# Last stage's weights taken apart in layer 3, last rows not stored

## The edit

The last layer loads Wd1 and Wd2 in five pieces of 128x1024 into three buffers `raw`, and VectorE takes one piece apart at the end of each of its steps 3, 5, 7, 9 and 11. The output weights stand in SBUF from before layer 3 on, at the address they had in the last stage; the weights of layer 3 are put at the other end of SBUF, and the other buffers of layer 3 move up. The loops of SyncE and VectorE are unrolled in layer 3. Layer 3 no longer stores its rows to `h_rows`, which nothing reads after it. The output of the squares, which nothing reads, is in bfloat16 in all layers. In the last stage three loads are left, `out_b`, `out_g` and `bd2`, and only GpSimd waits for them.

```diff
+def output_weights(nc, ctx, column):
...
+    w.wd1 = [sb(f"wd1_{n}", [P, KH, MID], F32R) for n in ("hi", "lo")]
+    w.wd2 = [sb(f"wd2_{n}", [P, KM, D], F32R) for n in ("hi", "lo")]
...
-def layer(nc, env, number, weights, h_dram):
+def layer(nc, env, number, weights, h_dram, outputs=None, output_rows=None):
...
+        RAW = 3
+        APART = (3, 5, 7, 9, 11)
...
+        raw = sb("raw", [P, RAW, KH * MID]) if outputs else None
-        unread = sb("unread4", [P, SUB, HID])
+        unread = sb("unread4", [P, SUB, HID], BF16)
...
+            def fetch(i):
+                if i >= RAW:
+                    sp.wait_ge(raw_apart, 2 * (i - RAW) + 2)
+                if i == 0:
+                    sp.dma_start(raw[:, 0, :].rearrange("p (k n) -> p k n", n=MID), output_rows[0].rearrange("(k p) n -> p k n", p=P)).then_inc(raw_in[0], 16)
+                else:
+                    sp.dma_start(raw[:, i % RAW, :], output_rows[1][(i - 1) * P:i * P, :]).then_inc(raw_in[i % RAW], 16)
...
+                if outputs and g == 1:
+                    for i in range(RAW):
+                        fetch(i)
...
+                if outputs and g == 8:
+                    for i in range(RAW, 1 + KM):
+                        fetch(i)
-                if inside(g - 3, T):
+                if not outputs and inside(g - 3, T):
                     sp.wait_ge(h_done.sem, h_done.after(g - 3))
                     sp.dma_start(rows(g - 3), env.rows[:, bass.ds((g - 3) * SUB, SUB), :]).then_inc(h_out, 16)
...
+            def take_apart(i):
+                hi, lo = piece(i)
+                dve.wait_ge(raw_in[i % RAW], i // RAW * 16 + 16)
+                v.tensor_copy(hi, raw[:, i % RAW, :]).then_inc(raw_apart, 1)
+                dve.wait_ge(raw_apart, 2 * i + 1)
+                v.tensor_tensor(lo, raw[:, i % RAW, :], hi.bitcast(F32), ALU.subtract).then_inc(raw_apart, 1)
...
+                if outputs and g in APART:
+                    take_apart(APART.index(g))
...
-            sp.dma_start(x1b[:].rearrange("p s d -> p (s d)")[:, 0:KH * MID], Wd1.rearrange("(k p) n -> p k n", p=P)).then_inc(weights_in, 16)
-            sp.dma_start(x1o[:], Wd2.rearrange("(k p) n -> p k n", p=P)).then_inc(weights_in, 16)
...
-            for to, of in ((x1b[:, 1, :], bd2), (g_b[:], out_g), (bb_b[:], out_b)):
+            for to, of in ((x1o[:, RO - 1, :], bd2), (bb_b[:], out_b), (g_b[:], out_g)):
                 sp.dma_start(to, of.partition_broadcast(P)).then_inc(weights_in, 16)
-            sp.wait_ge(split, WHOLE)
-            sp.wait_ge(bias_done, 1)
...
             pool.wait_ge(bias_done, 1)
-            pool.wait_ge(split, WHOLE)
...
-            pe.wait_ge(split, WHOLE)
...
-            act.wait_ge(weights_in, LOADS)
...
-            dve.wait_ge(weights_in, LOADS)
-
-            parts = ((wd1, x1b[:].rearrange("p s (k n) -> p (s k) n", n=MID)[:, 0:KH, :]), (wd2, x1o[:]))
-            for i, (w, whole) in enumerate(parts):
-                v.tensor_copy(w[0][:], whole).then_inc(split, 1)
-                dve.wait_ge(split, 2 * i + 1)
-                v.tensor_tensor(w[1][:], whole, w[0][:].bitcast(F32), ALU.subtract).then_inc(split, 1)
...
+                    weights = layer_weights(nc, held, i, "left" if i < LAYERS - 1 else "right")
...
+                        outputs = output_weights(nc, tables, column)
+                        layer(nc, env, i, weights, h, outputs, (L1_gnn_Wd1, L1_gnn_Wd2, L1_gnn_bd1))
```

More of the change, by code:

```diff
@@ L1656, in _, with layer_weights @@
                                         ALU.is_equal).then_inc(sel_done.sem, 1)
-def layer_weights(nc, ctx, number):
+def layer_weights(nc, ctx, number, side):
     w = Env()
     def sb(name, shape):
-        return ctx.enter_context(nc.sbuf_tensor(f"weights{number}_{name}", shape, F32))
+        return ctx.enter_context(nc.sbuf_tensor(f"weights{number}_{name}", shape, F32, side=side))
     w.wa = sb("wa", [P, KH, HID])
@@ L1682, in load_weights, with sb @@
         sp.dma_start(to[:], of.partition_broadcast(P)).then_inc(weights_in, 16)
-def layer(nc, env, number, weights, h_dram):
+def output_weights(nc, ctx, column):
+    w = Env()
+    def sb(name, shape, dt=F32):
+        return ctx.enter_context(nc.sbuf_tensor(f"outputs_{name}", shape, dt))
+    w.wd1 = [sb(f"wd1_{n}", [P, KH, MID], F32R) for n in ("hi", "lo")]
+    w.wd2 = [sb(f"wd2_{n}", [P, KM, D], F32R) for n in ("hi", "lo")]
+    w.bd1_col = column[:]
+    return w
+def layer(nc, env, number, weights, h_dram, outputs=None, output_rows=None):
     with ExitStack() as ctx:
@@ L1706, in layer @@
         split = sem("split4")
+        raw_in = [sem(f"raw_in{i}") for i in range(RAW)]
+        column_in = sem("column_in")
+        raw_apart = sem("raw_apart")
         h_in = [sem(f"h4_in{u}") for u in range(R)]
@@ L1724, in layer, with piece @@
         SPLITS = 8
+        def piece(i):
+            if i == 0:
+                return [w[:].rearrange("p k n -> p (k n)") for w in outputs.wd1]
+            return [w[:, i - 1, :] for w in outputs.wd2]
         @block.sync
         def _(sp):
+            def fetch(i):
+                if i >= RAW:
+                    sp.wait_ge(raw_apart, 2 * (i - RAW) + 2)
+                if i == 0:
+                    sp.dma_start(raw[:, 0, :].rearrange("p (k n) -> p k n", n=MID), output_rows[0].rearrange("(k p) n -> p k n", p=P)).then_inc(raw_in[0], 16)
+                else:
+                    sp.dma_start(raw[:, i % RAW, :], output_rows[1][(i - 1) * P:i * P, :]).then_inc(raw_in[i % RAW], 16)
             def rows(g):
@@ L1735, in step @@
                     sp.dma_start(h_row[:, u], rows(g)).then_inc(h_in[u], 16)
-                if inside(g - 3, T):
+                if outputs and g == 1:
+                    for i in range(RAW):
+                        fetch(i)
+                    with nc.allow_non_contiguous_dma("a column of weights"):
+                        sp.dma_start(outputs.bd1_col, output_rows[2].rearrange("(k p) -> p k", p=P)).then_inc(column_in, 16)
+                if outputs and g == 8:
+                    for i in range(RAW, 1 + KM):
+                        fetch(i)
+                if not outputs and inside(g - 3, T):
                     sp.wait_ge(h_done.sem, h_done.after(g - 3))
                     sp.dma_start(rows(g - 3), env.rows[:, bass.ds((g - 3) * SUB, SUB), :]).then_inc(h_out, 16)
-            run(sp, T, R, 3, step)
-            sp.wait_ge(h_out, GROUPS * 16)
+            if outputs:
+                for g in range(T + 3):
+                    step(g, g % R, g // R)
+                sp.wait_ge(column_in, 16)
+            else:
+                run(sp, T, R, 3, step)
+                sp.wait_ge(h_out, GROUPS * 16)
         @block.tensor
@@ L1904, in step, with network_outputs @@
                                            ALU.add).then_inc(h_done.sem, 1)
-            run(dve, T, R, 2, step, last=R)
-def network_outputs(nc, env, Wd1, bd1, Wd2, bd2, out_g, out_b, x1b_dram, out):
+                if outputs and g in APART:
+                    take_apart(APART.index(g))
+            if outputs:
+                for g in range(T + 2):
+                    step(g, g % R, g // R)
+            else:
+                run(dve, T, R, 2, step, last=R)
+def network_outputs(nc, env, weights, bd2, out_g, out_b, x1b_dram, out):
     with ExitStack() as ctx:
@@ L1916, in network_outputs @@
         RB = 2
-        wd1 = [sb(f"wd1_{n}", [P, KH, MID], F32R) for n in ("hi", "lo")]
-        wd2 = [sb(f"wd2_{n}", [P, KM, D], F32R) for n in ("hi", "lo")]
+        wd1, wd2, bd1_col = weights.wd1, weights.wd2, weights.bd1_col
         hT = [sb(f"hT_{n}", [P, 2, 2, KH, PAIR], F32R) for n in ("hi", "lo")]
         dT = [sb(f"dT_{n}", [P, 2, KM, GROUP], F32R) for n in ("hi", "lo")]
-        bd1_col = sb("bd1_col", [P, KM])
         g_b = sb("g_b", [P, D])
@@ L1936, in network_outputs @@
         weights_in = sem("weights_in5")
-        split = sem("split5")
         bias_done = sem("bias_done5")
@@ L1959, in network_outputs @@
         U = 2 * SUB
-        LOADS = 6 * 16
-        WHOLE = 4
+        LOADS = 3 * 16
         def products(out, lhs, rhs, n_k):
@@ L1980, in _ @@
         def _(sp):
-            sp.dma_start(x1b[:].rearrange("p s d -> p (s d)")[:, 0:KH * MID], Wd1.rearrange("(k p) n -> p k n", p=P)).then_inc(weights_in, 16)
-            sp.dma_start(x1o[:], Wd2.rearrange("(k p) n -> p k n", p=P)).then_inc(weights_in, 16)
-            with nc.allow_non_contiguous_dma("a column of weights"):
-                sp.dma_start(bd1_col[:], bd1.rearrange("(k p) -> p k", p=P)).then_inc(weights_in, 16)
-            for to, of in ((x1b[:, 1, :], bd2), (g_b[:], out_g), (bb_b[:], out_b)):
+            for to, of in ((x1o[:, RO - 1, :], bd2), (bb_b[:], out_b), (g_b[:], out_g)):
                 sp.dma_start(to, of.partition_broadcast(P)).then_inc(weights_in, 16)
-            sp.wait_ge(split, WHOLE)
-            sp.wait_ge(bias_done, 1)
             def step(t, u, q):
@@ L2012, in _ @@
```

(15 more changed lines are left out.)

## The program it belongs to

```python
for i in range(N_LAYERS):
    agg = segment_sum(h[src], dst, num_segments=n)
    z = relu((h + agg) @ layer_Wa[i] + layer_ba[i])
    z = z @ layer_Wb[i] + layer_bb[i]
    z = relu(layernorm(z, layer_ng[i], layer_nb[i]))
    h = h + z
delta = relu(h @ Wd1 + bd1) @ Wd2 + bd2        # 256 -> 512 -> 1024
out = layernorm(layernorm(x + delta, out_g, out_b))
```

## Where the time went without the edit

| what | value |
|---|---|
| median of 3 runs | 3513.75 us |
| profiled execution | 3511.69 us, its span 3509.8 us |
| granted TensorE clock, mean | 0.932 |
| TensorE busy | 2897.9 us (83% of the span) |
| VectorE busy | 2139.9 us (61%) |
| ScalarE busy | 1752.5 us (50%) |
| GpSimd busy | 1447.4 us (41%) |
| store of the rows `h_rows<-rows` | 60 of 512 KB |

### Profiler output for the unedited kernel

How to read it: one execution, slowest core, us unless ns; L and a number is a source line. 1 busy time by engine, 2 the same in 40 slices (tenths; PEclk the granted TensorE clock), 3 DMA queues, 4 the chain that set the end, 5 groups by cost and what they waited for, 6 DMA issues and landing times. The chain is left out here.

```text
span 3509.8 us, 58470 instructions
## 1 busy us (share of the span) xinstructions
PE 2897.9 (83%) x17260; PEld 2422.5 (69%) x17260; DVE 2139.9 (61%) x3888; ACT 1752.5 (50%) x3559; POOL 1447.4 (41%) x1521
## 2 busy tenths in 40 slices
PE   0899992335676999999999978967977895999998
PEld 0799981223455999999999856745755664888886
DVE  7466666778663666666666424732752575777777
ACT  0566550012143444444444355744754673777777
POOL 1677507771082222222222373365347332333333
PEclk9999995557698999999999999999999997999999
DMA  0555534431554333333333233433343343444443
GB/s 6 161 158 151 157 119 135 124 113 58 190 162 135 120 120 120 118 118 120 120 120 120 83 103 94 144 117 101 120 133 105 101 138 126 150 150 150 150 150 139
DMA packets 246427, 438.65 MB, mean 125 GB/s; under 512 B 36748, under 2 KB 165558, under 8 KB 246278
## 3 DMA queue, kind: packets, MB, share of 16 engines
q1 hardware_dynamic: 154518, 284.34, 25.0%
q10 hardware_dynamic: 61840, 87.75, 6.8%
q0 software_dynamic: 29920, 64.64, 6.8%
HBM read 279.34 MB, written 157.06 MB: 124 GB/s over the span
## 5 line engine op out<-in xcount | busy, mean ns | idle before, releaser
L1283 POOL TENSOR_TENSOR mid_x_buf<-mid_x_buf,mid_bd_b 128x256 f32<-128x256 f32 x320 | 237.6, 778 | 666.1 <-ACT mid_xn L1400 666.1
L2022 POOL TENSOR_TENSOR post_x1o<-post_x1b,post_bb_b 128x1024 f32<-128x1024 f32 x80 | 192.3, 2404 | 378.0 <-DMA post_x1b<-x1b_rows 378.0
L1625 PE MATMUL sum_bank<-sum_h_src,sum_sel_l 128*128 x1056 | 268.3, 400 | 92.7 <-SPq L1594 62.3
L1605 POOL DMA_INDIRECT sum_h_src<-h_rows,packed x294 | 283.5, 964 | 89.5 <-issue 84.4
L1842 POOL TENSOR_TENSOR layer_z<-layer_z,weights_nb_b 128x256 f32<-128x256 f32 x240 | 171.6, 748 | 339.2 <-DVE layer_z L1886 339.2
L1625 PEld LDWEIGHTS sum_bank<-sum_h_src,sum_sel_l 128*128 128x128 f32 x1056 | 195.6, 195 | 166.6 <-issue 143.0
L1654 DVE TENSOR_TENSOR sum_sel_l<-iota_row,pointers 128x512 f32<-128x512 f32 x132 | 91.1, 694 | 289.2 <-PE sum_bank L1625 278.2
L1515 DVE TENSOR_TENSOR mid_hidT_lo<-mid_hid,mid_hidT_hi 128x256 fp32r<-128x256 f32 x160 | 94.0, 587 | 241.8 <-ACT mid_hidT_hi L1415 241.8
L1752 PE MATMUL layer_a_ps<-layer_zT,weights_wa 128*128 128x512 f32 x480 | 216.4, 594 | 1.3 <-DVE layer_aT_lo L1856 1.3
L577 DVE TENSOR_TENSOR pre_xT_lo<-pre_xT_ps,pre_xT_hi 128x1024 fp32r<-128x1024 f32 x80 | 98.0, 1225 | 162.5 <-ACT pre_xT_hi L512 162.5
L1241 PE MATMUL mid_w_ps<-mid_xnT_hi,inputs_w_hi 128*128 128x256 f32 x1280 | 181.8, 284 | 1.3 <-DVE mid_xnT_lo L1479 1.0
(11 more groups left out here) (275 smaller groups left out, 8137.8 us busy)
## 6 DMA issues: line engine op xcount, KB each, us to landing
x1b_rows<-mid_x_buf ACTq DMA_DIRECT2D x80, 512.0 KB, 3.4
post_x1b<-x1b_rows SPq DMA_DIRECT2D x80, 512.0 KB, 3.4
pre_x_buf<-in_x_dram SPq DMA_DIRECT2D x79, 512.0 KB, 3.7
mid_x_buf<-in_x_dram SPq DMA_DIRECT2D x79, 512.0 KB, 4.5
out_dram<-post_x1o SPq DMA_DIRECT2D x78, 512.0 KB, 2.6
layer_h_row<-h_rows SPq DMA_DIRECT2D x60, 512.0 KB, 4.4
h_rows<-rows SPq DMA_DIRECT2D x60, 512.0 KB
scores_prow<-pair_pointers SPq DMA_DIRECT2D x44, 256.0 KB, 3.5
```

Of the source, the lines that this page charges most:

```text
L1283: ins = nc.gpsimd.tensor_tensor(x_buf[:, s, n:n + HID], x_buf[:, s, n:n + HID], bd2_b[:, n:n + HID], ALU.add)
L1605: pool.indirect_dma_start(out=h_src[:, i, :], out_offset=None, in_=h_dram, in_offset=bass.IndirectOffsetOnAxis(ap=env.packed[:, i, 0:1], a ...
L1625: nc.tensor.matmul(bank[:, bass.ds(tile & (BANKS - 1), 1), 0:HID], sel[:, k // QUAD % R, u, :], h_src[:, bass.ds(item, 1), :], start=False ...
L2022: nc.gpsimd.tensor_tensor(x1o[:, r, :], x1b[:, u % RB, :], bb_b[:], ALU.add).then_inc(x1o_done.sem, 1)
```

## Forecast, written ahead of the run

The prediction took TensorE to set the last stage's time, unable to start before the stage's weights are in. Head 20.8 us plus stores 2.4 minus pieces 6 gave 17 us, from 3513.8 to 3496.5 us, range 3489 to 3507.

## On the chip

Faster: a run takes 0.63% less time than it did.

The changed kernel takes 3493.37 us, the median of 5 runs (3491.51 to 3496.17), beside 3514.38 us for the kernel before in its 5 runs. The ratio is 0.9937, with a 95% interval of 0.9922 to 0.9952. The profiled execution has a span of 3489.8 us instead of 3509.8, so 20.0 us less; it is the fastest of the five (3491.51 us).

A forecast was written before the change was run, and what follows sets the result against it.

The forecast's parts named there:

- Head of the last stage: First transposes to first low half of the rows: without the loads it starts near 3.5 us instead of 24.3, 20.8 less.
- The new chain: Start of the last stage: 1.9 us of transposes, 1.0 us on ScalarE, then VectorE; low half near 3.5 us in.
- The stores of the last rows, no longer made: Between last rows and first transposes: not storing takes some 2.4 of the 3.8 us, an estimate.
- The pieces in layer 3: Five pieces added to VectorE, 1.8 to 1.9 us each; 1.2 us of each passed on, 6 us in all.
- a little more at the next: Layer 3, addition after the one losing 0.8 us: a further small loss, making 1.2 us per piece in all.
- A slower layer 3 or last stage by the moved buffers or the other beat of loads: Strongest way to a slower kernel: 0.3 us lost in each of 80 tiles, giving 3521 us; slower had chance 0.06.
- The half clock between layer 3 and the last stage: After the joint of layer 3 and last stage: half clock stays, since TensorE still idles some 10 us.

## Review

### Why the prediction was right, and where a term was off

The forecast was 3496.5 us, 17 us faster; the median is 3493.37, inside the range of 3489 to 3507, and the span of the profiled execution fell by 20.0 us. The main cause of the measured outcome is that the head of the last stage is gone. Before, VectorE made the first low half of the rows, which TensorE's products need, 24.23 us after the first transposes, behind the loads and the taking apart of the weights; now it makes it after 3.03 us. That gains 21.2 us; all other parts together cost 1.2 us.

- Head of the last stage: 20.8 us forecast, 21.2 measured. The forecast took it as two waits in a row, the loads until 2921.1 us and then the taking apart until 2931.7. With the loads moved into layer 3 but the taking apart done at the layer's end, 9.3 us came back and 11.9 stayed saved, so both parts are shown. The 11.9 us come from loading the weights earlier and from no longer waiting for the three other loads, which landed only 8.6 us after the first transposes; what each of the two is worth no run separates. The new chain was taken as 3.5 us and measured 3.03.
- The stores of the last rows, no longer made: an estimate of 2.4 us, and 3.0 measured. With the stores alone put back the distance from the last rows to the first transposes grew by 3.13 us, and layer 3 went at the same pace. So 3.13 of these 3.97 us are the landing of one store.
- The pieces in layer 3: 6 us forecast, 3.4 measured. This is the term that was off most. The forecast had rightly seen that VectorE is idle for 1.04 us ahead of the addition that frees a product bank, and that of a piece of 1.8 to 1.9 us the rest, 0.8 us, is passed on there; but it then added "a little more at the next" addition and took 1.2 us. No more was lost at the next one: each piece of 1.86 us made its pair of steps longer by 0.70 us in all. With half pieces of 1.06 us nothing was passed on at all. With an operation of 1.27 us more in each piece, 3.13 us in all, the whole addition was passed on, and three of the five pairs of steps were 1.97 us longer than without a piece. The delay was paid once and not again at the next handover. Both costs, 0.70 us of 1.86 and 1.97 of 3.13, leave 1.16 us free, 0.1 more than VectorE's idle time; where that tenth lies was not followed up.
- A slower layer 3 or last stage by the moved buffers or the other beat of loads, the strongest way to a slower kernel: it didn't come. The steps of layer 3 without a piece take 7.44 us as before. In the last stage TensorE's products with Wd2 take 390 and 389 ns as before, and from the first low half to the end it is 578.94 us instead of 578.13. About half of these 0.8 us is there by the first addition of the residual, 18.53 instead of 18.15 us after the low half. The clock is at its lower level until about 2.2 us after the first product instead of 1.4. The rest was not followed up; of four other kernels with the same last stage three had 578.43 to 578.64 us and one 578.88.
- The half clock between layer 3 and the last stage stays, as forecast: TensorE is idle for 9.55 us there (12.59 before), and its granted clock is 0.50, the lower level of 1.2 GHz, between 2905 and 2915 us.

The sum of what was measured is 21.2 + 3.0 - 3.4 - 0.8 = 20.0 us. The forecast fell 3 us short, and its largest miss is the 2.6 us of the pieces.

### What to carry to other kernels

Look at the head of each stage for work that depends on nothing before it, as weights do, and move it to a stage where its engine has idle time; both its loads and its operations count. Let no engine wait for a load that it doesn't need yet. What the work cost in the new place was, to about 0.1 us, its length less the idle time that its engine had before the next handover on the critical path, in each step, so cut it into pieces as long as that idle time: here pieces of 1.86 us cost 0.70 us each, and the same work in pieces of 1.06 us cost nothing. A store at the end of a stage cost its landing before the barrier, 3.13 us here, though its traffic was free.

### What the runs showed of the hardware

VectorE's subtraction of the same shape took very different times. These are rows of one line each, of the kernel before and then of the kernel after:

```profile
L2141 DVE TENSOR_TENSOR post_wd_lo<-post_x1b,post_wd_hi x1: 3245/3245/3245, 2921.8 to 2921.8; 128x1024 fp32r<-128x1024 f32 x1
...
L2013 POOL TENSOR_TENSOR post_bb_b<-post_bb_b,post_x1b x1: 2845/2845/2845, 2921.2 to 2921.2; 128x1024 f32<-128x1024 f32 x1
```

```profile
L1925 DVE TENSOR_TENSOR outputs_wd_lo<-layer_raw,outputs_wd_hi x5: 1224/1224/1226, 2780.6 to 2842.9; 128x1024 fp32r<-128x1024 f32 x5
```

In the kernel before, GpSimd has its own subtraction of 2.85 us in the same 2921.2 us, and VectorE's takes 3.25 us; in layer 3, where GpSimd was idle by then (for 6.46 us before its next operation at 2783.69 us), it takes 1.22. In the kernel before the two ran side by side for 2.16 us (GpSimd's from 2921.16 to 2924.01 us, VectorE's from 2921.85), and VectorE's took 2.03 us longer. So taking the weights apart in the head had cost 2 us more than the operation needs. By the Trainium skill, GPSIMD Engine Reference, Specifications, GpSimd shares its SBUF interface with VectorE and collides with VectorE instructions that have two inputs in SBUF. The trace agrees, with 3.25 beside 1.22 us; no run leaves out GpSimd's operation alone, so that nothing else slowed it is not shown.

TensorE's clock fell behind a short wait, but not each time. With a second subtraction behind each piece in layer 3 TensorE had five waits of about 1.78 us in a stretch where it was otherwise busy. Behind the first the granted clock fell from 1.00 to 0.50 for some 3 us, and the first two pairs of steps took 1.36 us more than the additional operations explain; in the window of the second (1.77 us, 2804 to 2808 us) it stayed at 1.00, and the windows of the other three show 1.00 too. What sets the first wait apart is open.
